# VectorE order in the opening groups of a self-attention row: a unit of cross-attention maxima read ahead of the row's residual

**Profile.** The page is one execution under the profiler, slowest core; times in us unless marked ns, Lnnn a source line. Parts: engine busy times, 40 slices in busy tenths (PEclk is TensorE's granted clock), DMA queues, the critical chain, the costliest instruction groups (busy, mean ns, idle before and its releaser), DMA issues. The chain is left out here.

```text
span 934.5 us, 17985 instructions
## 1 busy us (share of the span) xinstructions
PE 837.5 (90%) x7082; PEld 374.7 (40%) x7082; DVE 718.8 (77%) x1370; ACT 651.8 (70%) x1171; POOL 200.1 (21%) x269
## 2 busy tenths in 40 slices
PE   8989889999788899999999999999999998757665
PEld 5555656556455323232322232223222322135443
DVE  3756754644344789999999999999999993769972
ACT  1223534213222799999999999999999999846786
POOL 2421333000000001033223322331001000540664
PEclk9999999999998899999999999999999999879997
DMA  8000000000000200000000000000000000000002
GB/s 290 24 23 0 2 1 1 1 1 0 1 1 1 91 2 1 2 2 2 2 2 2 2 1 2 2 2 1 2 2 2 2 2 2 1 1 0 1 17 74
DMA packets 8994, 13.30 MB, mean 14 GB/s; under 512 B 1037, under 2 KB 7118, under 8 KB 8654
## 3 DMA queue, kind: packets, MB, share of 16 engines
q1 hardware_dynamic: 8910, 12.15, 3.8%
HBM read 9.92 MB, written 2.10 MB: 13 GB/s over the span
## 5 line engine op out<-in xcount | busy, mean ns | idle before, releaser
L1325 ACT ACTIVATE xprobs<-xs_ps 128x512 f32<-128x512 f32 x805 | 428.3, 597 | 26.1 <-PE xs_ps L1466 12.8
L1353 DVE TENSOR_REDUCE part_max<-m_ps 128x1 f32<-128x512 f32 x704 | 426.9, 681 | 12.8 <-PE m_ps L1442 10.8
L1477 PE MATMUL xo_ps<-xprobs,values_sb 128*32 128x256 f32 (+1 forms) x3328 | 268.8, 394 | 15.6 <-ACT outT L1301 6.8
L1466 PE MATMUL xs_ps<-q_feats,key_feats 52*128 52x512 f16 x805 | 241.7, 384 | 5.4 <-ACT xprobs L1325 3.9
L1442 PE MATMUL m_ps<-key_feats,q_feats 50*128 50x512 f16 x704 | 215.4, 383 | 0.0
L1477 PEld LDWEIGHTS xo_ps<-xprobs,values_sb 128*32 128x32 f32 (+1 forms) x3328 | 67.5, 108 | 153.5 <-ACT xprobs L1325 129.2
L1466 PEld LDWEIGHTS xs_ps<-q_feats,key_feats 52*128 52x128 f16 x805 | 53.3, 94 | 174.3 <-ACT xprobs L1325 140.1
L533 ACT ACTIVATE probsT<-tp 128x512 f32<-128x512 f32 (+3 forms) x43 | 23.4, 544 | 134.9 <-PE tp L940 134.9
L954 PE MATMUL o_ps<-v_sb,probsT 128*128 128x256 f32 x302 | 79.9, 392 | 3.6 <-DVE x_sb L776 3.4
L954 PEld LDWEIGHTS o_ps<-v_sb,probsT 128*128 128x128 f32 x302 | 53.6, 192 | 15.5 <-issue 7.0
L1235 POOL TENSOR_TENSOR normal<-out_sb,xtotal_inv 128x256 f32<-128x256 f32 x16 | 9.9, 619 | 212.9 <-DVE xtotal_inv L1370 212.9
(11 more groups left out here) (254 smaller groups left out, 1073.0 us busy)
## 6 DMA issues: line engine op xcount, KB each, us to landing
out_dram<-x_sb SPq DMA_DIRECT2D x8, 256.0 KB, 2.1
x_sb<-x_dram SPq DMA_DIRECT2D x3, 512.0 KB, 10.4
cos_sb<-cos_dram SPq DMA_DIRECT2D x4, 256.0 KB, 5.0
sin_sb<-sin_dram SPq DMA_DIRECT2D x4, 256.0 KB, 5.5
ctx_sb<-ctx_in_dram SPq DMA_DIRECT2D x1, 1024.0 KB
q_feats<-max_rows SPq DMA_DIRECT2D x64, 2.0 KB
w1f<-w_dram SPq DMA_DIRECT2D x1, 1024.0 KB, 4.9
w2f<-w_dram SPq DMA_DIRECT2D x1, 1024.0 KB, 7.0
```

Of the source, the lines that this page charges most:

```text
L1325: nc.scalar.activation(probs[n % 2][0:keys, h, :], score_bank(r, k, h)[0:keys, :], ACT.Exp, scale=1.0 / GAIN).then_inc(exps_done, 1)
L1353: nc.vector.tensor_reduce(parts[:, t, h, c:c + 1], bank[:], AX.X, ALU.max).then_inc(max_read, 1)
L1466: nc.tensor.matmul(score_bank(r, k, h)[0:keys, :], key_feats[half, (r % GROUPS * HG + h) // 2, k * P:k * P + keys], q_feats[r % GROUPS][ha ...
L1477: last = nc.tensor.matmul(o_ps[h * 32:(h + 1) * 32, cols], values_sb[0:keys, k, g * HG + h, :], probs[n % 2][0:keys, h, cols], start=k == ...
```

**Old kernel.**

| | before |
|---|---|
| median of 3 runs | 935.28 us (934.45 to 936.8) |
| the profiled execution | 936.29 us, span 934.5 us, mean granted clock 0.974 |
| TensorE matmul busy | 837.5 us, 90% of the span |
| VectorE busy | 718.8 us, 77% |
| ScalarE busy | 651.8 us, 70% |
| read of a unit of maxima from the bank (VectorE, L758) | x42, mean 688 ns |
| maximum of a row of scores (VectorE, L769) | x16, mean 1290 ns |

**Computes.**

```python
def _L0_attn_ref(x, Wq, Wk, Wv):                      # x is (1, 2048, 256) after a layernorm
    Qr, Kr = _rotate(x @ Wq.T, cos, sin), _rotate(x @ Wk.T, cos, sin)
    V = x @ Wv.T
    scores = jnp.einsum('bqd,bkd->bqk', Qr, Kr) / jnp.sqrt(jnp.float32(d))
    mask = jnp.tril(jnp.ones((T, T), dtype=bool), k=1)
    attn = jax.nn.softmax(jnp.where(mask[None], scores, -jnp.inf), axis=-1)
    return jnp.einsum('bqk,bkd->bqd', attn, V)

def reference(x, ctx_1024, mask_BxS2_ik0, ...):
    x = x + _L0_attn_ref(_layernorm(x), ...)
    x = x + _L0_xattn_ref(_layernorm(x), ctx_1024, ctx_1024, mask_BxS2_ik0, ...)   # softmax over 1601 keys
    x = x + _L0_ffn_ref(_layernorm(x), ...)
    return x
```

**Change tried.** In the plan, groups 14 and later that open a row now take a unit of maxima (two before group 20) at `mid` too, where they had it at `end` alone; the list of 52 units is therefore used up in group 33 instead of in group 38. On VectorE, in an opening group, the work of `mid` is now done between `row_max` and `residual`, not behind both. The order on TensorE and ScalarE follows the plan as before.

```diff
         units = [("max", (0, j)) for j in range(NMAX)]
         for g in range(14, NG):
-            opening = g == first_group(GROUP[g][0])
-            for where in ((self.end,) if opening else (self.mid, self.end)):
+            for where in (self.mid, self.end):
                 for n in range(2 if g < first_group(10) else 1):
                     if units:
                         where[g].append(units.pop(0))
...
                 if g == first_group(i):
                     if i + 1 < TILES:
                         row_max(i + 1)
-                    if i:
-                        residual(i - 1)
                 tasks(PLAN.mid[g])
+                if g == first_group(i) and i:
+                    residual(i - 1)
                 tasks(PLAN.end[g])
```

**After the run.** About level: a run takes 0.21% more time than it did.

The changed kernel takes 937.9 us (median of 20 runs) where the kernel before takes 936.13 us (20 runs): ratio 1.0021, 95% interval 1.0012 to 1.0031. In a second comparison, 11 runs against 29, the ratio is 1.0010 (1.0000 to 1.0020). By the medians the change makes the kernel 0.9 to 1.8 us slower, and the second interval reaches down to no difference.

The account below looks back on a forecast made before the run. TensorE was taken to set the pace between 158 and 282 us. Losses of 3.2 us in the openings, less 0.9 us of read waits, gave +2.3 us: 937.6 us, range 932.8 to 941.2.

Parts of the forecast that it names:

- loses 3.2 us over seven openings: Openings of rows 8 to 14: 0.4 us each for 8 to 10 and 14, 0.3 for 11, 0.65 each for 12 and 13.
- 0.9 us of waiting for reads comes back: TensorE's waits for reads of maxima: perhaps 0.9 us goes, since groups 34 to 38 become free of units.
- only 4.9 us if both waits vanished: TensorE, 158 to 282 us: most to gain, 3.4 us waiting for the residual plus 1.5 us for reads from one bank.
- the strongest way to a gain: Moved product fills the residual wait, transposes cover the rest; most of 4.9 us goes, 931.5 us; any faster result 0.17.
- Row 12 was costed too high: Row 12's opening: accumulation about 1.1 us later, for 0.4 us of work done early, a loss of about 0.65 us.
- Rows 8 and 9 were costed too low: Openings of rows 8 and 9: a loss of 0.4 us estimated for each.
- another stretch at a low clock behind a longer wait: Upward risk: a longer wait in two rows could bring another granted clock dip, costing 1 to 2 us.

**Why the prediction was right, and where its sizes were off.**

The forecast was 937.6 us, 2.3 us over the time before, and 937.9 us was measured. The kernel before took 936.13 us in the same comparison, so the change cost 1.8 us, and 0.9 us in a second comparison. The forecast reasoned that the moved unit's read must follow the row maximum on VectorE; that the unit closing the group needs the same bank, so that its product, the transposes and the accumulation come later; that this loses 3.2 us over seven openings; and that 0.9 us of waiting for reads comes back. The wait that it described is there, and the direction was right. It left out that the residual, too, now stands behind the read. That the time came out within 0.3 us is partly luck: at an equal clock the stage lost 0.94 to 1.14 us and not 2.3.

**The cause.** In an opening group VectorE is held by the row maximum. The change puts the read of the moved unit straight behind it, ahead of all that TensorE needs next. Two things come later by that: the bank for the unit that closes the group, whose product waits for the read (1.52 us in row 12's opening) with the next transposes and the accumulation in line behind it, and the residual, which the accumulation needs as well. In that opening the accumulation started 3.55 us after the start of the row maximum instead of 2.95 us; the difference, 0.6 us, is the read's share of VectorE (0.59 us).

With the first units' reads left out (eight maxima were then not computed), and nothing of the plan or of TensorE's order changed, the stage's stretch from row 9's maximum to the last residual took 134.43 us at full clock, where the changed kernel took 137.17 us (its waits filled with discarded transposes to hold the clock) and the kernel before 136.03 us (filled too). With the reads put behind the residual they came later still, and the kernel took 952.65 us. So the loss comes from where the reads stand in VectorE's queue, and not from the plan's moving units out of late groups.

Which of the two paths binds is not shown, and they end together. In row 12's opening the accumulation starts 0.46 us after the transposes do, where 0.43 or 0.44 us is usual when nothing holds it, and 0.15 us after the residual ends, as in the kernel before. So a bank of its own for the moved unit would hardly bring the accumulation forward there, since the residual would still end where it does; no run tried that. The Trainium skill, in "PSUM — Partial Sum Buffer", section "PSUM bank collisions raise a hardware error", says that a TensorE write and a VectorE access to one bank and quadrant at once are an error and are not arbitrated, so with one bank the wait can't simply be dropped; no run here tried that either.

**The bound on the gain: "only 4.9 us if both waits vanished".** The 3.4 us of waiting for the residual left the list of waits, but the dependence did not go: in the openings of rows 8, 10, 11, 12 and 13 the accumulation still starts 0.15 or 0.16 us after the residual ends, and the moved product, the stall and the transposes only cover the time until then. The waits for reads of maxima grew from 2.2 us to 6.9 us over all banks (1.5 to 4.7 us in the shared one). That the moved product fills the wait was named as the strongest way to a gain, to 931.5 us; it happens once the reads are gone, and is then worth 1.6 us in the stage (136.03 to 134.43 us).

**The terms.** These are the losses that the forecast put on each opening. Delay is how much later the accumulation starts after the end of the row maximum, in the changed kernel against the kernel before; a unit's product done early is worth 0.22 us, the distance at which two of them follow each other.

| opening of | delay, us | units moved | delay less units, us | forecast, us |
|---|---|---|---|---|
| row 8 | 1.20 | 2 | 0.76 | 0.4 |
| row 9 | 1.35 | 2 | 0.91 | 0.4 |
| row 10 | -0.02 | 1 | -0.24 | 0.4 |
| row 11 | 0.36 | 1 | 0.14 | 0.3 |
| row 12 | 0.59 | 1 | 0.37 | 0.65 |
| row 13 | 0.60 | 1 | 0.38 | 0.65 |
| row 14 | 0.01 | -1 | 0.23 | 0.4 |
| sum | 4.09 | 7 | 2.55 | 3.2 |

Row 12 was costed too high, 1.1 us of delay for 0.6, because the closing unit (0.39 us) and the transposes (0.60 us) were added by their durations. Matmuls overlap: the accumulation starts 0.69 us after the start of the closing unit, not 1.0 us. Rows 8 and 9 were costed too low, because the forecast counted one moved unit in every opening and these have two, and so two reads ahead of the residual; in row 9 it is the transposes of the normalised queries that wait 0.66 us for the first of them. Row 10 loses nothing, and its two units are of the short form, whose read takes 0.43 us and not 0.69.

**The read waits given back, 0.9 us.** The stage ends 0.94 us later, so 2.55 - 0.94 = 1.6 us was given back. It was not waits for reads, which grew. One piece can be named: a unit in row 13 waited 1.12 us for the copy of query features in the kernel before; that unit is done earlier now, and a wait of 0.30 us is left there.

**The clock.** The forecast set aside 1 to 2 us, outside its sum, for another stretch at a low clock behind a longer wait. Such a stretch costs 1.0 to 1.2 us here, and it doesn't follow a wait of 1.2 to 1.5 us every time. Sorted by the mean granted clock of the execution, the change costs 0.8 to 1.7 us at an equal clock (at 0.974, 935.5 us in 40 executions before and 936.5 us in 10 after), which agrees with the 0.94 to 1.14 us in the stage; and 40 of the 63 executions of the kernel before whose clock is on record had 0.974, against 13 of 31 at 0.974 or above after. Three of those 31 fell to 0.965, at 941.3 us in the mean. That the lower clock is the rest of the 1.8 us is likely and stays open: with the waits filled the changed kernel took 936.66 us (ratio 1.0006, 0.9996 to 1.0015), which its own second comparison (936.85 us) nearly reaches unfilled, and the kernel before, filled too, stayed at 936.0 us.

**What to carry to other kernels.**

Before giving a waiting engine more work, see which buffer that work ends in, when it comes free, and what stands behind the reader. Here the product cost 0.22 us, and its read, behind a 2 us reduction in VectorE's queue, held back by 0.59 us both the next user of the bank and the residual that TensorE was waiting for. Work moved into a wait gains only if it doesn't push back what ends the wait. A wait that is gone from a list of waits may only be covered: compare the time from the releasing instruction to the released one, 0.15 us before and after here. And add up a pipelined engine by distances between starts, not by the durations of the rows.

**What the runs showed of the hardware.**

TensorE's clock fell behind waits of little more than a microsecond: after 1.17, 1.22 and 1.52 us of waiting, products took nearly twice their time (four in 1.91 us instead of 1.03), that is at the lower of its two levels, 1.2 GHz. With the granted clock at 0.86 over 12 us and 0.87 over 13 us, that is an estimated 3 to 4 us at the lower level. It is not certain: behind the same 1.17 us wait in the same group the clock fell in one execution and not in another. With small transposes of the identity in two such waits, 1.15 and 0.93 us of them, the profile shows 1.00, and executions with a low mean clock were fewer (2 of 11 at 0.972 or less against 17 of 31; in the kernel before with its waits filled, 0 of 11 against 7 of 21). The Trainium skill, in "TensorE: Matmul & The Clock Gate", section "Part 1: The HAM clock gate", says that idleness lowers the clock, for idle gaps longer than these; here the clock fell behind the waits above, in some executions. It also says that the number of slow matmuls at a kernel's start varies from run to run, which these traces, taken in mid-kernel, resemble.

What is saved by holding the clock in one stage need not reach the end: in the kernel before with its waits filled the stretch was 1.2 us shorter in the profiled execution, but the granted clock was 0.78 instead of 0.84 from 300 to 330 us, where the next stage begins, and the median did not move. Whether the first brought on the second stays open.
